# Two graph convolutions and a routed expert layer: degrees, scaling and table store placed ahead of the edge tables, and the one-hots of the convolutions built in another way

**Profile.** How to read it: one execution, slowest core, us unless ns; L and a number is a source line. 1 busy time by engine, 2 the same in 40 slices (tenths; PEclk the granted TensorE clock), 3 DMA queues, 4 the chain that set the end, 5 groups by cost and what they waited for, 6 DMA issues and landing times.

```text
span 5238.3 us, 87605 instructions
## 1 busy us (share of the span) xinstructions
PE 4162.6 (79%) x23918; PEld 2647.3 (51%) x23918; DVE 3565.2 (68%) x8820; ACT 1620.1 (31%) x4219; POOL 3508.6 (67%) x3320
## 2 busy tenths in 40 slices
PE   7789947888888878888888875888998988887750
PEld 3567834444444445444444445555565555556640
DVE  7788845666666666777677758666666666666666
ACT  0778932333333323333333321112112111122220
POOL 3888866777777764777777771777777776644420
PEclk9999978999999999999999985999999999985555
DMA  1200015333333343333333344222222238852228
GB/s 29 51 2 2 2 21 155 96 93 96 93 95 95 95 86 102 97 98 98 98 98 98 98 93 120 54 49 52 49 48 52 49 51 45 45 71 89 93 67 273
DMA packets 252560, 405.69 MB, mean 77 GB/s; under 512 B 76512, under 2 KB 167070, under 8 KB 252312
## 3 DMA queue, kind: packets, MB, share of 16 engines
q0 software_dynamic: 127488, 229.95, 23.6%
q1 hardware_dynamic: 88476, 140.24, 8.3%
q10 hardware_dynamic: 36348, 32.38, 1.8%
HBM read 342.66 MB, written 59.22 MB: 77 GB/s over the span
## 4 chain that ended last, share of the span: by engine, by line
POOL 51%; issue 19%; PE 8%; DMA 3%; DVE 3%; SPq 0%; DVEq 0%; ACT 0%; POOLq 0%; ACTq 0%
POOL phase L540 32%; POOL big L576 19%; PE ps L883 3%; PE ps L891 3%; DMA phase<-gcn_table,gcn_tables 1%; DMA phase<-expert_out 1%; PE ps L715 1%; PE ps L739 1%; PE ps L672 1%; DVE phase L1730 1%; DMA big<-gat_table,gat_tables 1%; DVE big L1311 1%; DVE big L1321 0%; PE ps L706 0%; DMA gcn_table<-big 0%
## 5 line engine op out<-in xcount | busy, mean ns | idle before, releaser
L540 POOL DMA_INDIRECT phase<-gcn_table,gcn_tables x1664 | 1758.9, 1057 | 619.6 <-issue 498.3
L739 PE MATMUL ps<-phase 128*128 128x256 f32 x3328 | 1069.2, 418 | 256.8 <-DMA phase<-gcn_table,gcn_tables 246.5
L576 POOL DMA_INDIRECT big<-gat_table,gat_tables x1072 | 1011.6, 944 | 368.9 <-issue 359.8
L672 PE MATMUL ps<-node_tiles 128*128 128x512 f16 (+1 forms) x6144 | 1104.6, 314 | 162.9 <-ACT node_tiles L917 110.5
L917 ACT ACTIVATE node_tiles<-node_tiles,late 128x128 f16<-128x128 f16 x2048 | 709.9, 393 | 1551.9 <-DVE node_tiles L1247 1549.1
L1381 DVE TENSOR_TENSOR big<-big,ps 128x256 f32 x1664 | 696.1, 418 | 519.4 <-PE ps L739 430.9
L672 PEld LDWEIGHTS ps<-node_tiles 128*128 128x128 f16 x6144 | 510.1, 97 | 726.4 <-ACT node_tiles L917 240.5
L1567 DVE TENSOR_REDUCE red<-ps 128x4 f32<-128x512 f32 x1072 | 725.6, 687 | 213.0 <-PE ps L821 211.9
L739 PEld LDWEIGHTS ps<-phase 128*128 128x128 f32 x3328 | 526.8, 192 | 555.5 <-issue 296.6
L1246 DVE TENSOR_SCALAR node_tiles<-iota,late 128x1072 f16<-128x1072 f16 x1024 | 565.0, 552 | 210.9 <-PE ps L672 157.8
L531 POOL DMA_INDIRECT gcn_scattered<-big x416 | 542.4, 1304 | 209.2 <-issue 209.2
(11 more groups left out here) (276 smaller groups left out, 4067.0 us busy)
## 6 DMA issues: line engine op xcount, KB each, us to landing
phase<-gcn_table,gcn_tables POOLq DMA_INDIRECT x1664
expert_out<-phase ACTq DMA_DIRECT2D x196, 128.0 KB, 1.8
phase<-expert_out SPq DMA_DIRECT2D x49, 512.0 KB, 5.2
phase<-ffn_in_t SPq DMA_DIRECT2D x48, 512.0 KB
phase<-gat_dlo_rows SPq DMA_DIRECT2D x34, 512.0 KB, 3.6
big<-gat_table,gat_tables POOLq DMA_INDIRECT x1072
big<-gat_dlo_rows SPq DMA_DIRECT2D x33, 512.0 KB, 3.3
gcn_table<-big SPq DMA_DIRECT2D x14, 896.0 KB, 4.4
```

The lines of the kernel that those rows point to most:

```text
L540: pool.indirect_dma_start(out=msg[t % RING], out_offset=None, in_=table[:, :], in_offset=bass.IndirectOffsetOnAxis(ap=g.idx[:, t:t + 1], a ...
L576: pool.indirect_dma_start(out=gat_rows[:, t, :], out_offset=None, in_=TR[:, :], in_offset=bass.IndirectOffsetOnAxis(ap=g2.idx[:, t:t + 1], ...
L672: last = mm(to, g.oh_lo[0:g.EP, k, j, :], g.oh_hi[0:g.EP, k, at:at + w], start=False, stop=False, skip_group_check=True)
L739: last = mm(PS[6 + k // 2 % 2][:, half:half + D], SC[:, h % 2, k, :], msg[slot], start=True, stop=True, skip_group_check=True)
```

**Starting point.**

- time, median of 3 runs (lowest to highest): 5252.97 us (5251.65 to 5257.34)
- the profiled execution, its own time: 5240.06 us
- its span in the trace: 5238.3 us
- busy: PE / DVE / ACT / POOL: 4162.6 / 3565.2 / 1620.1 / 3508.6 us
- sorting and tables, up to the first gather of the first convolution: 0 to 800.3 us
- the two convolutions, with the second weight matrix between them: 800.3 to about 3155 us
- attention, experts and the rest: about 3155 to 5238.3 us

**Computes.**

```python
def _gcn_conv(x, W, b, src, dst, num_nodes):
    h = x @ W
    deg = jax.ops.segment_sum(jnp.ones(src.shape[0], dtype=h.dtype), dst, num_segments=num_nodes)
    dinv = jnp.where(deg > 0, jax.lax.rsqrt(deg), 0.0)
    norm = dinv[src] * dinv[dst]
    msg = h[src] * norm[:, None]
    out = jax.ops.segment_sum(msg, dst, num_segments=num_nodes)
    return out + b
...
x = x + _L0_gnn_ref(_layernorm(x, axis=-1), edge_index, L0_gnn_W1, L0_gnn_b1, L0_gnn_W2, L0_gnn_b2)
x = x + _L0_ffn_ref(_layernorm(x, axis=-1)[None], L0_ffn_W_gat, ..., L0_ffn_edge_index)[0]
```

**Modification.** Five things are changed.

- One batch more of g1's columns is placed by PE: XPE is 25 x 16 = 400, XT 400. The work on x in that loop begins one batch later (PH0 = 12), and the ranking of g2 stays in batches 8 to 23. The scatter is handed over in parts of 192 and 208 columns where it was 208 and 208.
- Degrees, `dinv`, the scaling of x times W1 and its store to G1 are taken out of `tables(g1)` and from behind it, and put ahead of it. They wait for `sort_close` alone. On SP the seven stores now stand ahead of the wait for the scatter and the load of its table.
- `tables(g1)` writes the lanes a second time, as f32 (`lanes`), in two more instructions.
- The lane one-hots of a group in the convolutions are made by 8 instructions `tensor_scalar`, one for each tile, each with its column of `lanes` as the scalar, instead of the one `tensor_tensor`.
- The narrow one-hot of a g2 column is no longer made on DVE. ACT writes the distance |lane - rank| (`Abs` with the negated rank as bias), and the two payloads become `Relu(-4096 * distance + payload)`; ACT waits for the free slot itself. The rank is negated once (one DVE instruction of 128 x 1024).

```diff
-XPE = 24 * CB
+XPE = 25 * CB
...
-        PH0 = 11
+        PH0 = 12
+        handed = [0, XT // CB // 2 * CB, XT]
...
-            for h in range(2):
-                sp.wait_ge(s_sca[h], 16 * sum(1 for t in range(XT) if t // G % 2 == h))
-            sp.dma_start(g1.tmp(5, I32)[:, 0:g1.NT], sct).then_inc(s_load, 16)
             for q in range(STORES):
                 sp.wait_ge(ph[0]["dv"], 4 * (q + 1))
...
+            for h in range(2):
+                sp.wait_ge(s_sca[h], 16 * sum(1 for t in range(XT) if t // G % 2 == h))
+            sp.dma_start(g1.tmp(5, I32)[:, 0:g1.NT], sct).then_inc(s_load, 16)
...
+            def distance(g, i, k):
+
+                act.wait_ge(g.s_pl, i * 4 + k + 1)
+                alone(act)
+                nc.scalar.activation(g.oh_lo[0:g.EP, k, 2, :], iota16[0:g.EP, 0:P], ACT.Abs,
+                                     bias=g2.rank[0:g.EP, bass.ds(i * 4 + k, 1)]).then_inc(s_lo, 1)
+
             def scale(g, i, k):
 
-                act.wait_ge(g.s_oh, i * 4 + k + 1)
-                alone(act)
+                act.wait_ge(s_lo, i * 4 + k + 1)
                 for n, val in enumerate((g2.pa, g2.pb)):
-                    nc.scalar.activation(g.oh_lo[0:g.EP, k, n, :], g.oh_lo[0:g.EP, k, 2, :], ACT.Copy,
-                                         scale=val[0:g.EP, bass.ds(i * 4 + k, 1)]).then_inc(g.s_ab, 1)
+                    nc.scalar.activation(g.oh_lo[0:g.EP, k, n, :], g.oh_lo[0:g.EP, k, 2, :], ACT.Relu, scale=-4096.0,
+                                         bias=val[0:g.EP, bass.ds(i * 4 + k, 1)]).then_inc(g.s_ab, 1)
...
-                v.tensor_scalar(g.oh_hi[0:p, k, 0:g.NT], iota16[0:p, 0:g.NT], at(g2.hi), None, ALU.is_equal)
-                last = v.tensor_scalar(g.oh_lo[0:p, k, 2, :], iota16[0:p, 0:P], at(g2.rank), None, ALU.is_equal)
-                last.then_inc(g.s_oh, 1)
+                v.tensor_scalar(g.oh_hi[0:p, k, 0:g.NT], iota16[0:p, 0:g.NT], at(g2.hi), None,
+                                ALU.is_equal).then_inc(g.s_oh, 1)
...
+                    if g is g1:
+                        ch.inc(v.tensor_scalar(lanes[:, at:at + w], hi, -1.0, None, ALU.add))
...
-                    one_hots(g1, j, SC[:, h % 2, :, :]).then_inc(c["s"], 1)
+                    for k in range(G):
+                        last = v.tensor_scalar(SC[:, h % 2, k, :], iota32[:, :], lanes[:, bass.ds(j * G + k, 1)], None,
+                                               ALU.is_equal)
+                    last.then_inc(c["s"], 1)
...
-            tables(g1)
+            ch.step(v.tensor_scalar(g2.rank[:, :], g2.rank[:, :], -1.0, None, ALU.mult))
+            vec.wait_ge(g1.s_done, 1)
+            v.tensor_scalar(one[0][:, nb], DEG, 1.0, None, ALU.add).then_inc(s_deg, 1)
+            vec.wait_ge(s_degq, 1)
+            ch.step(v.reciprocal(dinv[:, nb], one[1][:, nb]))
+            vec.sem_inc(s_dinv, 1)
             vec.wait_ge(ph[0]["ev"], NBIN)
             for q in range(STORES):
                 for u in range(q * XG, q * XG + 4):
                     v.tensor_scalar(xtile(u), xtile(u), dinv[:, u:u + 1], None, ALU.mult).then_inc(ph[0]["dv"], 1)
+            tables(g1)
```

More of the change, by code:

```diff
@@ L200, in build @@
         OB = early[10].bitcast(BF16).rearrange("p (s h b k) -> p s h b k", s=2, h=2, k=CW)
+        assert g1.NT <= early_words[9] + early_words[10]
+        lanes = LATE[:, sum(early_words[:9]):sum(early_words[:9]) + g1.NT]
         base_f, base_i = early[10][:, 0:RW], early[10][:, RW:2 * RW].bitcast(I32)
@@ L276, in build @@
         s_raw = sem("gcn_raw_hots")
-        s_deg = sem("s_deg")
+        s_deg, s_dinv = sem("s_deg"), sem("s_dinv")
         s_degq = sem("s_degq")
@@ L305, in build @@
         s_dl, s_dtp, s_dte, s_dlt = sem("dlo_ready"), sem("dlo_turned"), sem("dlo_evicted"), sem("dlo_stored")
-        s_ex, s_sx, s_gate = sem("s_ex"), sem("s_sx"), sem("s_gate")
+        s_ex, s_sx, s_lo = sem("s_ex"), sem("s_sx"), sem("gat_lane_distance")
         f_in = [sem(f"f_in{u}") for u in range(U)]
@@ L331, in build @@
         XT = g1.T - XPE
-        PH0 = 11
+        PH0 = 12
+        handed = [0, XT // CB // 2 * CB, XT]
         STORES = NBIN // XG
-        assert NBIN % XG == 0 and XT % (2 * CB) == 0 and (XPE // CB - PH0) * 4 > NBIN and XPE // CB - 8 == g2.T // CB // 4
+        assert NBIN % XG == 0 and XT % CB == 0 and (XPE // CB - PH0) * 4 > NBIN and XPE // CB - 8 >= g2.T // CB // 4
         rank_banks = lambda g, r: (0, 1) if g is g1 and r % 3 == 0 else (2, 3) if g is g1 and r % 3 == 1 else (
@@ L526, in _ @@
                 n = t // G
-                if t % (XT // 2) == 0:
-                    pool.wait_ge(s_scat, 1 + t // (XT // 2))
+                if t in handed:
+                    pool.wait_ge(s_scat, 1 + handed.index(t))
                 if n >= 2 and t % G == 0:
@@ L760, in _ @@
                             count_round(g2, r)
-                    if b >= 8:
+                    if 8 <= b < 24:
                         rank_round(g2, 4 * (b - 8) + q)
@@ L989, in keep_gat @@
                      ).then_inc(s["ev"], 1)
-            act.wait_ge(g1.s_ready, 1)
+            act.wait_ge(s_dinv, 1)
             act.wait_ge(ph[0]["ev"], NBIN)
@@ L1228, in scattered @@
             def scattered(part):
-                p, w = g1.EP, XT // 2
-                cols = slice(part * w, (part + 1) * w)
-                ranked(g1, part * w, (part + 1) * w)
+                p, cols = g1.EP, slice(handed[part], handed[part + 1])
+                ranked(g1, handed[part], handed[part + 1])
                 addr, gone, word = g1.tmp(1, I32)[0:p, cols], g1.tmp(6)[0:p, cols], g1.tmp(5, I32)[0:p, cols]
@@ L1290, in tables @@
                 ch.step(last)
-                if g.with_degree:
-                    v.tensor_scalar(one[0][:, nb], DEG, 1.0, None, ALU.add).then_inc(s_deg, 1)
-                    vec.wait_ge(s_degq, 1)
-                    ch.step(v.reciprocal(dinv[:, nb], one[1][:, nb]))
                 vec.sem_inc(g.s_ready, 1)
@@ L1337, in norm_x2 @@
                                     ALU.subtract, ALU.mult).then_inc(ph[2]["xn"], 1)
-            def one_hots(g, j, out_):
-                return v.tensor_tensor(out_, iota32[:, :].unsqueeze(1).to_broadcast([P, G, P]),
-                                       g.dlo[:, bass.ds(j * G, G)].unsqueeze(2).to_broadcast([P, G, P]), ALU.is_equal)
             row_regs = [vec.alloc_register(f"dve_bin{k}") for k in range(G)]
@@ L1424, in _ @@
                     rank_hots(g1, rounds1 + r + 2)
-                if (r + 1) * CB in (XT // 2, XT):
-                    scattered((r + 1) * CB // (XT // 2) - 1)
+                if (r + 1) * CB in handed:
+                    scattered(handed.index((r + 1) * CB) - 1)
             ranked(g1, XT, g1.T)
@@ L1471, in _ @@
                         high(b * CB + 4 * q + k)
-                    if b >= 8:
+                    if 8 <= b < 24:
                         rank_read(g2, 4 * (b - 8) + q)
-                    if 2 <= b < PH0 - 2 and q == 1:
+                    if 2 <= b < 9 and q == 1:
                         norm_stats((b - 2) * 7, (b - 1) * 7)
```

3 lines of the change are left out of this document (added).

**After the run.** Faster: a run takes 2.9% less time than it did.

The changed kernel takes 5099.8 us (median of 3 runs, 5096.94 to 5101.45) against 5252.97: a ratio of 0.9705, 95% interval [0.9686, 0.9724]. On another chip, in five runs beside twelve of the kernel before, it was 0.9699 [0.9686, 0.9712]. The forecast was 5106.

A forecast was written before the change was run, and what follows sets the result against it. POOL, sending indirect DMAs, was taken to bound the convolutions, and the scatter the sorting. Saving 40 us at the sorting's end and 107 (122 - 10 - 5) in the convolutions gave 5253 - 147 = 5106 us, range 5055 to 5185.

The forecast's parts named there:

- POOL as the bound: Convolutions: POOL's gathers, pauses and waits fill 2265 us, so a longer gather lengthens the kernel one for one.
- The 147 us: Whole kernel: total saving forecast, 40 us at the sorting's end plus 107 us in the convolutions.
- The wide ones' 64.5: Convolutions: gather delay behind g2's wide one-hots, 64.5 us, assumed to stay; could be 30 or 110.
- Waits for PE, 7.9 us: Convolutions: POOL's waits for PE, forecast to grow by 5 us as the 16-slot ring is full more often.
- The rule on the port: Convolutions: skill page read as saying tensor_tensor does not stall DMAs but tensor_scalar does; by it the convolutions save nothing.
- hold as one: Rival, convolutions: eight lane one-hots block gathers like one 1.6 us instruction, 88 us more delay, 5301 us; chance 6%.
- another reason: Rival, convolutions: gathers behind lane one-hots are late for some other cause, nothing saved there, 5265 us; chance 4%.
- SP's queue: Sorting's end: scattered table's load may wait behind the stores, landing at 751.5 us, or 743 if not.
- the rival: Sorting's end: stores share DMA engines with the scatter, among other delays; 20 of 40 us remain, 5126 us; chance 7%.
- worth nothing while POOL is the bound: Convolutions: narrow one-hots moved to ACT lighten DVE by up to 170 us, beside POOL, so save no time.
- 6% of room: Convolutions: POOL's forecast 2153 us against PE's 2020 without waits for gathers, so POOL stays the bound.
- the first rival: Convolutions: PE and DVE become the bound and eat half of the gain there, 5160 us; chance 13%.

The follow-up runs named there:

- e7: The changed kernel with a group's eight lane one-hots as eight tensor_tensor instead of eight tensor_scalar: 5090.2 us, ratio 0.9712 to the kernel before.
- e12: e10 with the load of the scattered table issued by ACT instead of SP: 5050.17 us, ratio 0.9634 to the kernel before.
- e2: The kernel before with the sorting part alone (one batch more on PE, new order of scaling, stores and tables): 5209.79 us, ratio 0.9945.
- e3: The kernel before with the eight short lane one-hots alone, narrow one-hots still on DVE: 5355.32 us, ratio 1.0222.
- e1: The kernel before with both convolution parts (eight lane one-hots, narrow one-hots on ACT), sorting as before: 5128.17 us, ratio 0.9788.
- e10: The changed kernel with 32-bit bin offsets and each wide one-hot cut into four instructions: 5061.24 us, ratio 0.9636 to the kernel before.
- e5: e3 with the convolutions' bin offsets as 32-bit instead of 16-bit words: 5124.76 us, ratio 0.9779 to the kernel before.
- e6: The changed kernel with the convolutions' bin offsets as 32-bit words: 5086.73 us, ratio 0.9705 to the kernel before.
- e8: The kernel before with the new order of the sorting part alone, without the batch more: 5222.33 us, ratio 0.9959.

**Why the prediction was right, and where not.**

**POOL as the bound, and the late gathers.** The 147 us were 153: 40 for the sorting (40.3) and 107 for the convolutions (112.8). Lane one-hots were to cost gathers 10 us instead of 122 and cost 14.1; they take 0.281 us each and eight 1.66 (medians). The wide ones' 64.5, kept, became 50.1, which lies in the bounds given. Waits for PE, 7.9 us, were to grow by 5 and fell to 4.0. These two terms were 23 us too dear, and the sum still came out 6 us off, as the lane one-hots cost 4 us more than assumed and three others stood at nothing: 4.5 us more of late gathers behind neither kind, 4 more of POOL's pauses, 4.5 more of its wait between the two convolutions (78.4 for 73.9). That it came out so near is in part luck. The mean was to be 980 to 1000 ns (987), the median 946 (946), none near 1.9 us (longest 1.40).

**The rule on the port.** In the changed kernel no gather behind the eight takes longer than 1.40 us, and the eight did not hold as one; in e7 they did, twice in 358. The long tensor_tensor delayed up to 181 gathers by up to 1.1 us, in every kernel that had it, and the delay left with it. The prediction read only half of the page that it set against the change. The Trainium skill, "SBUF — State Buffer", section "Who interferes with whom", reports a tensor_tensor that was not seen to stall DMAs, but it also states that a DVE instruction with two SBUF inputs contends with a GpSimd instruction that reads SBUF, and not with one that only writes it. The trace agrees with that sentence: the gathers read their row numbers from SBUF (`gcn_tables` in their rows), and 140 of them were late behind the long tensor_tensor. So the page did not speak against the change, and the rival "another reason" had no rule behind it. That a shared port is what they contend for is the page's account; the runs show the delay and what it hangs on.

**The sorting.** The sum was right, its working only in part, and that its errors cancelled is luck. The close came at 721.1 for 724.6 and the last scatter ended at 734.6 for 737; against that, the table load landed at 748.9 where I had 743 without and 751.5 with SP's queue. The queue was the wrong reason: e12 leaves the time that the stores take of the DMA engines, which stood in the text only under the rival. And the 40 us are not all kept while the long one-hots stay: 30.0 in e2, where late gathers took 9.6 back. Beside the short ones they are kept.

**What failed: "worth nothing while POOL is the bound".** The step compared PE without its waits for gathers, 2020 us, with POOL's 2153, and so left 6% of room. That sum has no term for DVE's sequencer: the load of the offsets, 1.83 us in each of 208 groups, is in no busy time and in no row that I had read. One long instruction covered 1.26 us of it in the median; eight short ones cover 0.78, and the run is 0.45 us longer. So with the lane one-hots alone PE and DVE become the bound, the first rival (there 5160, given 13%; e3 measured 5355), and the ACT part, for which nothing was claimed, keeps the whole from it: with both, POOL waits for PE 13 times. On this point the forecast was lucky: without the part that it took for worthless, the convolutions by themselves lose 115 us (e3) where they now gain 112 (e1). That PE waited 110 us for ACT only because ACT came behind DVE had been seen; that it would decide had not. PE's wait for ACT at the g2 columns did go, as predicted, but 121.6 us for DVE's wide one-hot came in its place, covered by POOL.

**What to carry to other kernels.**

Before calling a part worth nothing, look at what it would cover if another part makes its engine later: two parts that each cost time alone (+115 and +47 us) saved 112 together. Where the gaps of an engine end in "issue", read its sequencer's rows, above all register loads in a loop, and give such a load a long instruction to run behind, or a 32-bit word to read. Where, as here, one engine's instructions hold up a stream of small DMAs, try short ones, even if they make that engine busier (e10), and take their cost as a range, since it depends on how the two beats fall.

**What the runs showed of the hardware.**

- A load of eight registers from 16-bit words in SBUF took 1.82 to 2.08 us, from 32-bit words 0.59 to 0.87 (e5, e6). The Trainium skill, "DMA: Bandwidth & Descriptors", section "Latency and other measured facts", gives about 600 ns as the floor of a `tensor_load`: the 32-bit ones lie on it, the 16-bit ones take three times that.
- The load on the sequencer began, in the median, 0.05 us before the start of one instruction of 1.22 us, and 0.88 us behind the start of the first of a run of eight of 0.28.
- A gather that starts up to 0.25 us ahead of a DVE instruction of 1.22 us is not held up (235 gathers); one that starts 0.06 to 1.0 us behind its start ends some 0.82 us after it (728 of 732).
- Eight tensor_tensor of 0.29 us back to back held a gather to their end in 2 of 358 cases, eight tensor_scalar of 0.28 us in none of 358 (e7, the changed kernel).
- With seven stores of 896 KB each in flight, the last scatter took 6.8 us to land instead of the 2.6 of e8, and a load of 416 KB 8.6 instead of 3.2.
